# The places of tensors in a partition: operands of split products at one remainder of 512 bytes

**Profile.** One profiled execution on the slowest core, in us unless ns is written; L12 is line 12 of the kernel. 1 busy time (PEld: TensorE's weight loads), 2 busy tenths in 40 slices (PEclk: granted clock), 3 DMA queues, 4 the chain that ended last, 5 costly groups with the idle time before them and its releaser, 6 DMA issues. The chain is left out here.

```text
span 1179.8 us, 18305 instructions
## 1 busy us (share of the span) xinstructions
PE 1113.3 (94%) x7376; PEld 841.4 (71%) x7382; DVE 549.3 (47%) x1144; ACT 470.8 (40%) x894; POOL 252.0 (21%) x237
## 2 busy tenths in 40 slices
PE   7999999999999999998999999999889988798977
PEld 6667777777777777677877887675567766577865
DVE  5103222222224444346446226677255547569786
ACT  4324333344443333441103222674256546444430
POOL 0001111000000000321452670770020020175342
PEclk9999999999999999999999999999999999898989
DMA  8023324142422333516232323533747353120020
GB/s 318 27 92 126 145 80 151 68 163 90 163 76 97 122 115 111 196 41 226 89 90 67 94 72 128 204 133 116 284 147 256 138 189 113 45 81 19 1 72 36
DMA packets 59140, 141.11 MB, mean 120 GB/s; under 512 B 5424, under 2 KB 14768, under 8 KB 53424
## 3 DMA queue, kind: packets, MB, share of 16 engines
q1 hardware_dynamic: 47968, 110.31, 27.3%
q10 hardware_dynamic: 11088, 29.63, 6.7%
HBM read 101.12 MB, written 38.80 MB: 119 GB/s over the span
## 5 line engine op out<-in xcount | busy, mean ns | idle before, releaser
L242 PE MATMUL bank<-ahead_ctx_hi,ahead_w_hi 128*128 128x512 f32 x384 | 160.5, 418 | 10.7 <-DVE ahead_w_lo L845 7.9
L242 PE MATMUL bank<-ahead_ctx_hi,ahead_w_lo 128*128 128x512 f32 x384 | 151.5, 395 | 0.0
L242 PE MATMUL bank<-ahead_ctx_lo,ahead_w_hi 128*128 128x512 f32 x384 | 151.2, 394 | 0.0
L876 DVE CUSTOM_DVE_ANT_0 xa_prob<-bank,xa_bias 128x512 f32<-128x512 f32 x64 | 41.7, 689 | 173.9 <-PE bank L657 164.0
L242 PEld LDWEIGHTS bank<-ahead_ctx_hi,ahead_w_hi 128*128 128x128 f32 x384 | 72.9, 190 | 55.7 <-issue 33.1
L461 ACT ACTIVATE xa_v<-bank 128x512 f32<-128x512 f32 x64 | 38.3, 599 | 174.6 <-PE bank L242 174.6
L242 PE MATMUL bank<-xa_wv_hi,ahead_ctx_hi 128*128 128x512 f32 x256 | 104.5, 408 | 0.0
L242 PE MATMUL bank<-xa_wv_lo,ahead_ctx_hi 128*128 128x512 f32 x256 | 101.2, 395 | 0.0
L242 PE MATMUL bank<-xa_wv_hi,ahead_ctx_lo 128*128 128x512 f32 x256 | 101.0, 394 | 0.0
L332 ACT ACTIVATE ahead_staging<-bank 128x512 f32<-128x512 f32 x64 | 38.0, 594 | 140.6 <-PE bank L242 136.0
L242 PEld LDWEIGHTS bank<-ahead_ctx_hi,ahead_w_lo 128*128 128x128 f32 x384 | 72.7, 189 | 15.9
(11 more groups left out here) (297 smaller groups left out, 2363.9 us busy)
## 6 DMA issues: line engine op xcount, KB each, us to landing
ahead_staging<-in_ff_w SPq DMA_DIRECT2D x32, 512.0 KB, 4.6
ahead_kv_d<-ahead_staging ACTq DMA_DIRECT2D x64, 256.0 KB, 2.3
xa_kv<-ahead_kv_d SPq DMA_DIRECT2D x16, 1024.0 KB, 6.7
xa_ctx_raw<-in_ctxT SPq DMA_DIRECT2D x32, 256.0 KB, 3.4
ahead_ctx_d<-ahead_ctx_hi SPq DMA_DIRECT2D x6, 1024.0 KB, 5.5
ahead_ctx_d<-ahead_ctx_lo SPq DMA_DIRECT2D x6, 1024.0 KB, 7.5
ahead_ctx_hi<-ahead_ctx_d ACTq DMA_DIRECT2D x6, 1024.0 KB, 7.7
ahead_ctx_lo<-ahead_ctx_d ACTq DMA_DIRECT2D x6, 1024.0 KB, 10.7
```

The costliest lines, as they stand in the source:

```text
L242: last = pe.matmul(out, lhsT[i], rhs[j], start=start and n == 0, stop=stop and n == 2)
L876: dve.tensor_tensor_reduce(prob[:, slot, :], core.bank[BS[r]][:, :], bias[:, :], -scale, 3.0e38, ALU.add, ALU.min, neg_max[:, slot:slot + ...
```

**Timings so far.**

- median of 3 runs: 1182.41 us (1181.85 to 1182.95)
- the profiled execution: its own time, its span: 1181.62 us, 1179.8 us
- TensorE matmul (PE) busy: 1113.3 us, 94%, 7376 instructions
- TensorE weight loads (PEld) busy: 841.4 us, 71%
- VectorE (DVE) busy: 549.3 us, 47%
- ScalarE (ACT) busy: 470.8 us, 40%
- GpSimd (POOL) busy: 252.0 us, 21%
- DMA: 141.11 MB, mean 120 GB/s

**Task.**

```python
x = x + L0_xattn(ln(x), ctx, ctx, mask)   # 16 heads of 64, 512 keys a sequence: Q, K, V, O products
x = x + L0_attn(ln(x))    # convolution, q/k/v products, running means, then 512 -> 2048 -> 512 with gelu
x = x + L0_ffn(ln(x))     # ternary weights, depthwise convolution, silu
x = x + L1_xattn(ln(x), ctx, mask)        # 16 heads of 32
x = x + L1_attn(ln(x))    # retention: a scan over the tokens, projections before and behind
x = x + L1_ffn(ln(x))     # xr, xk = mu*x + (1-mu)*x_prev;  sigmoid(xr@Wr) * (relu(xk@Wk)**2 @ Wv)
```

**Patch.**

`ternary_mean` is allocated in `Core`, ahead of the `ahead_` tensors, and `TernaryWeights` takes it from there. In the second attention the three small tensors of 32 bytes each go behind the weights and the outputs. In the mixer `hp` goes behind the weight stream's tensors, and in the channel mix `zp` behind `hi`, `lo` and `gate`. No instruction, semaphore or order of instructions is changed. (The norms' small tensors of the mixer stand behind the weight stream before, and behind `hp` after.)

```diff
@@ Core.__init__
         self.x = ctx.enter_context(nc.sbuf_tensor("x_tok", [P, NT, D], F32))
+        self.ternary_mean = ctx.enter_context(nc.sbuf_tensor("ternary_mean", [P, 2], F32))
         self.ln_raw, self.ln_mv, self.ln_sd, self.ln_rs = [
@@ KeyedAttention.run
             bias = sb("bias", [P, KEYS])
-            neg_max, row_sum, inv_sum = [sb(s, [P, 2 * per_ch]) for s in ("neg_max", "row_sum", "inv_sum")]
             wq = sb("wq", [P, NC, self.INNER])
             wo = wq
             wo_hi, wo_lo = sb("wo_hi", [P, n_ch, D], F32R), sb("wo_lo", [P, n_ch, D], F32R)
             o_hi, o_lo = sb("o_hi", [P, n_ch, TOK], F32R), sb("o_lo", [P, n_ch, TOK], F32R)
+            neg_max, row_sum, inv_sum = [sb(s, [P, 2 * per_ch]) for s in ("neg_max", "row_sum", "inv_sum")]
@@ mixer_stage
         hT_hi, hT_lo = sb("hT_hi", [P, NC, TOK], F32R), sb("hT_lo", [P, NC, TOK], F32R)
-        hp = sb("hp", [P, NC, B, S + 3])
-        full = hp[:, :, :, :].rearrange("p c b s -> p (c b s)")[:, 0:NC * TOK].rearrange("p (c t) -> p c t", c=NC)
         wc = v[:, :, :].rearrange("p a b -> p (a b)").rearrange("p (g k o) -> p g k o", g=4, k=4)
         hid = sb("hid", [P, 2, TOK])
         hid_hi, hid_lo = sb("hid_hi", [P, 2, TOK], F32R), sb("hid_lo", [P, 2, TOK], F32R)
...
         stream = WeightStream(core, ctx, "mx_w", [c for w in w_qkv for c in rows_of(w)] + ff)
+        hp = sb("hp", [P, NC, B, S + 3])
+        full = hp[:, :, :, :].rearrange("p c b s -> p (c b s)")[:, 0:NC * TOK].rearrange("p (c t) -> p c t", c=NC)
@@ TernaryWeights.__init__
-        self.mean = ctx.enter_context(nc.sbuf_tensor("ternary_mean", [P, 2], F32))
+        self.mean = core.ternary_mean
@@ channel_stage
         stream = WeightStream(core, ctx, "cm_w", tiles[head.TILES:])
         z = core.z
-        zp = sb("zp", [P, NC, B, S + 1])
         xr, xk, rest_r, rest_k, kact, krelu = [sb(s, [P, NC, TOK]) for s in ("xr", "xk", "rr", "rk", "ka", "kr")]
 
         hi, lo = [[sb(f"{s}{i}", [P, NC, TOK], F32R) for i in range(3)] for s in ("hi", "lo")]
         gate = sb("gate", [P, NT, D])
+
+        zp = sb("zp", [P, NC, B, S + 1])
         rest = sb("rest", [P, 2, NC])
```

**Predicted.** The prediction took TensorE to bound the first stages and the mixer. Mixer 1.5 us, last stage 0.6 us and value projection 1.5 us summed to 3.6 us off 1182.4 us: 1178.8 us, between 1175.2 and 1182.3 us.

**After the run.** The kernel now needs 0.5% less time.

The changed kernel takes 1174.97 us, the median of 6 runs (1174.42 to 1177.64); the kernel before took 1181.59 us beside it (6 runs, 1178.79 to 1182.95). The ratio is 0.995 with a 95% interval of 0.9933 to 0.9967: faster by 0.5%, clear of noise, with not one instruction more or fewer.

The account below looks back on a forecast made before the run.

Parts of the forecast that it names:

- Direction and mechanism: Whole kernel: no instruction changes, only matmuls' own time by operand places; TensorE-bound stages pass it on; 0.3% faster.
- The value projection: First attention: 768 matmuls, 3.4 us at the mixer's gain, counted as 1.5 us because something besides the remainder seemed to hold.
- The mixer: Mixer: 336 matmuls with operands at different remainders would each gain 4.5 ns, 1.5 us in all.
- The channel mix: Last stage: 144 matmuls with zp between operands, about 0.6 us at the same gain, if TensorE passes it on.
- The way to the other side: First attention: moved ahead tensors cost 2 ns more on 768 matmuls and as many ahead; about 1184 us; slower: 0.06.

**Why the prediction was right, and where it was not.**

**The main cause.** When the two operands of its split products stand 32, 64 or 128 bytes apart, counted as remainders of 512 bytes of their places in the partition, TensorE starts a 128x512 matmul about every 233 ns; when they stand 0 or 256 bytes apart, every 227 ns. The change brought 768 matmuls of the first attention's value projection (32 bytes apart before), 336 of the mixer (128 apart) and 144 of the channel mix (128 apart) to one place. With `ternary_mean` alone put back ahead of the value weights the attention loop took 422.5 us again, as before the change, against 419.1 us; with all operands shifted by 96 bytes together the kernel took 1174.81 us beside 1181.12 us of the kernel before, so the gain stayed whole; with the operands 256 bytes apart it took 1176.53 us beside 1182.34 us of the kernel before, the same ratio of 0.995.

**Direction and mechanism: right.** I argued that nothing but the matmuls' own time could change, that the mixer shows a dependence on the places (394 ns apart, 390 ns together, in the same window), and that TensorE bounds these stages, so that the time is passed on. All three held. In the attention loop, for instance, the 28 rows of the value projection shrank by 0.13 us each, 3.6 us together, and the loop by 3.4 us.

**Size: too small.** 1178.8 us was forecast, 3.6 us off; 1174.97 us was measured beside 1181.59 us, 6.6 us off, a median 0.2 us under the low end of the range of 1175.2 to 1182.3 us. That range was laid around a kernel before of 1182.41 us. As a share of that time it begins at 0.9939, and the measured ratio of 0.995 (0.9933 to 0.9967) lies in it, though the interval reaches just below.

- *The value projection, 1.5 us counted, 4.0 us measured* (52.3 to 51.7 us and 422.5 to 419.1 us). This is the term that was mis-sized. Its 768 matmuls at the mixer's gain gave 3.4 us (768 x 4.5 ns is nearer 3.5), and I cut that to under half, because the key projection, at one place already, had the longer mean in the first 270 us (397 against 395 ns), so that "something other than the remainder holds both". That step failed: most of what makes the key projection's mean long does not touch the value projection. It is the start of the kernel. Kernel before:

```profile
11.03 0.63 PE L242 MATMUL bank<-ahead_ctx_lo,ahead_w_hi 128*128 128x512 f32 x1
...
13.05 0.39 PE L242 MATMUL bank<-ahead_ctx_lo,ahead_w_hi 128*128 128x512 f32 x1
```

  After 7.9 us without a matmul, TensorE runs its first ones at 0.63 us each and at steps of 0.43 us, until 12.3 us. The channel mix, 1134.1 to 1138.5 us, shows the same durations and steps at a granted clock of 0.50 (1.2 GHz), so the start too ran at the lower clock, though the windows view has no clock below 1.00 for it. Three of the 136 matmuls of the group fall in it, and 3 x 0.24 us over 136 puts 5.3 ns on the mean. Another 2 ns come from the first matmuls of each row, which are slower; the key projection's rows have twelve, the value projection's 24. Leave the start of the kernel out, and the order turns round. Kernel before, 84 to 270 us:

```profile
L242 PE MATMUL bank<-xa_wv_hi,ahead_ctx_lo 128*128 128x512 f32 x105 | 41.4, 394 | 0.0
...
L242 PE MATMUL bank<-ahead_ctx_lo,ahead_w_hi 128*128 128x512 f32 x104 | 40.7, 391 | 0.0
```

  In a quiet stretch, with no other work in between, the difference is clean: the key projection at 389 ns and the value projection right behind it at 395 ns. Kernel before, 26 to 31.4 us and 32 to 39.5 us:

```profile
L242 PE MATMUL bank<-ahead_ctx_lo,ahead_w_hi 128*128 128x512 f32 x8 | 3.1, 389 | 0.0
...
L242 PE MATMUL bank<-xa_wv_hi,ahead_ctx_lo 128*128 128x512 f32 x11 | 4.3, 395 | 0.0
```
- *The mixer, 1.5 us counted, 2.1 us measured* (172.8 to 170.7 us). I priced a matmul by its duration, at 4.5 ns (the two rows give 394 less 390). Durations overlap; what adds up is the distance from start to start, which fell by more (233 to 227 ns in the value projection). The product of weights and hidden activations, which alternates with the tokens' product, gained a little as well: in the kernel before its first three steps behind each unit took about 232 ns.
- *The channel mix, 0.6 us counted, 0.3 us measured* (45.7 to 45.4 us). TensorE's busy time fell by 0.45 us there, and its idle time grew by 0.15 us, so part of the gain went into waits. Besides, ten of the 144 matmuls run at the lower clock, at steps of 0.43 us both before and after.
- *The way to the other side*, that the context and key weights, moved onto the others' remainder, would cost 2 ns more a matmul, did not come: the key projection's rows of twelve matmuls take 2.62 us from the first start to the last before and after, and shifting all operands by 96 bytes together changed nothing either. The 2 ns were the difference between the two means, which the start of the kernel had made.

**"One remainder of 512" is more than is needed.** With 256 bytes between them the operands are as fast as together; with 32, 64 and 128 they are slow, and about equally so (mixer 172.9 us for 32 and 172.8 us for 128, against 170.7 us together; channel mix 45.7 us for 64 and for 128, against 45.4 us). Other distances were not tried.

**What stays open.** The weights of the next matmul load while the present one streams. In the timeline of the kernel before:

```profile
32.33 0.40 PE L242 MATMUL bank<-xa_wv_hi,ahead_ctx_lo 128*128 128x512 f32 x1
32.33 0.19 PEld L242 LDWEIGHTS bank<-xa_wv_hi,ahead_ctx_hi 128*128 128x128 f32 x1
```

One can suppose that the two reads meet in SBUF, but no run took the load away, so this is not shown. The Trainium skill, "TensorE: Matmul & The Clock Gate", section "Step-by-step: what each phase is for", says that TensorE has two independent SBUF read ports and that loading the next weights takes no read bandwidth from the running matmul. The load is indeed hidden for the most part here (0.19 us within a step of 0.23), but the step depends on how the two operands' addresses stand to each other, by 6 to 7 ns. If it is the load's reads that cost them, the sentence holds to about 3%. Which pair counts was tried and not settled: with only the low context parts 128 bytes off, both the pass that loads them as the next weights (396 ns) and the pass that uses them (397 ns) were slow; with only the low value weights off, in a quiet stretch, only the pass that streams them (395 ns, its neighbours 388 and 389), but in the loop all three. Nor is it shown what a row does in its first matmuls, before it reaches 227 ns.

**What to carry to other kernels.**

Where TensorE bounds a stage and weight loads run under the matmuls, keep the weights' tensor and the streamed tensor at one remainder of 256 bytes in the partition (shown here for float32r matmuls of 128x512): put small and odd-sized tensors (means, row sums, padded activations) ahead of all big operands or behind them, or fill them up. It costs nothing and gave 0.5% here. Price such things by the distance from start to start in a quiet stretch at full clock. A mean duration over a whole stage mixes in matmuls at the lower clock and the slower starts of short rows: here three matmuls in 136 turned the order of two groups round, and that halved the forecast's largest term.

**What the runs showed of the hardware that was not expected.**

- The step of a 128x512 float32r matmul with its own weight load is 227 ns when the operands' places are 0 or 256 bytes apart and 233 ns when they are 32 bytes apart, at full granted clock. 128 bytes in the mixer and 64 in the channel mix cost about the same.
- Behind other work even well-placed operands are slower at first: in the value projection five steps of 232 ns on the average, then 227 ns. Behind another split product they need nothing of the kind: the mixer's products, which alternate, run at 227 ns from the first step after the change.
- One operand in three out of place can slow one pass in three (a quiet stretch: 389, 395 and 388 ns) or all of them (steps of 236, 234, 230 ns over and over in the loop), in the same execution.
- At the lower granted clock (0.50) the places made no difference that shows: the channel mix's first matmuls follow one another at 0.43 us with the operands 128 bytes apart and with them together.
